# A graph-attention and mixture-of-experts layer on one core: load order, one rstd, tile steps and dense start moved

## The edit

The loads of W1 and W2 move from ScalarE's queue, ahead of all its work, to the queue that loads x, behind x and the first two adjacency blocks; those two no longer wait for the weights. The rstd of chunk 2 is issued after 10 of the 16 stores of the first scatter. Tiles stay off the step behind a count, group 0's begin 2 table positions later, and in the tail tiles come in twos from step 5 rather than 6. Dense halves begin at tail step 9 rather than 6; the mixes of gathered rows keep their steps 15, 17, ... but the last one is not held at the end of the dense steps. The filling matmul in the first tail steps is doubled.

```diff
-    TURN_7, GATE_7, DENSE_0 = C * S + 4, C * S + 6, C * S + 6
+    TURN_7, GATE_7, DOUBLE_0, DENSE_0 = C * S + 4, C * S + 6, C * S + 5, C * S + 9
...
-        n0 = max(n0, ready)
+        n0 = max(n0 + 2 if g == 0 else n0, ready)
...
-                take = 1 if n0 < DENSE_0 or k % 2 else 2
-            elif p in (TURN_X, GATE) or (p == COUNT and ends_group(c - 1)):
+                take = 1 if n0 < DOUBLE_0 or k % 2 else 2
+            elif p in (TURN_X, GATE) or (p in (COUNT, COUNT + 1) and ends_group(c - 1)):
                 take = 0
...  # projected(n) and rows_at(n): DOUBLE_0 in place of DENSE_0
@@ block.sync
-            sp.wait_ge(wff_in, 64)
             load_adj(0)
             load_adj(1)
+            for b in range(FB):
+                sp.dma_start(w1_in[:].rearrange("p (b e f) -> p b e f", b=FB, e=E_N)[:, b],
+                             W1.rearrange("e d (b f) -> d b e f", f=P)[:, b]).then_inc(wff_in, 16)
+            for b in range(FB):
+                sp.dma_start(w2_in[:].rearrange("p (b e d) -> p b e d", b=FB, e=E_N)[:, b],
+                             W2.rearrange("e (b f) d -> f b e d", f=P)[:, b]).then_inc(wff_in, 16)
@@ block.gpsimd
+            RSTD_AT = 5
+            def in_scatter(c):
+                return c == GROUPS[0][-1] + 1
...
                 for i in range(NT[g]):
+                    if i == RSTD_AT and in_scatter(GROUPS[g][-1] + 1):
+                        second_rstd(GROUPS[g][-1] + 1)
...
             for c in range(LAST):
-                second_rstd(c)
+                if not in_scatter(c):
+                    second_rstd(c)
@@ block.scalar
-            (the same four loads of W1 and W2, on this engine's queue)
@@ block.tensor
             def keep_busy():
-                for _ in range(1):
+                for _ in range(2):
...
-                    elif p == COUNT + 1 and ends_group(c - 1):
+                    elif p == COUNT + 2 and ends_group(c - 1):
                         pe.wait_ge(c_rd, group_of(c - 1) + 1)
@@ block.vector
-                    if n == min(DENSE_0 + 9 + 2 * (v - V_TAIL), END):
+                    if n == DENSE_0 + 6 + 2 * (v - V_TAIL):
                         mix(v)
```

More of the change, by code:

```diff
@@ L117, in projected @@
     def projected(n):
-        return [m for m in range(M_T) if STEP_OF[m] + (LAG if C * S - 1 <= STEP_OF[m] < DENSE_0 else 1) == n]
+        return [m for m in range(M_T) if STEP_OF[m] + (LAG if C * S - 1 <= STEP_OF[m] < DOUBLE_0 else 1) == n]
     def half_at(n):
@@ L125, in rows_at @@
     def rows_at(n):
-        return [m for m in range(M_T) if STEP_OF[m] - (3 if STEP_OF[m] <= DENSE_0 else 4) == n]
+        return [m for m in range(M_T) if STEP_OF[m] - (3 if STEP_OF[m] <= DOUBLE_0 else 4) == n]
     def evicted_at(n):
@@ L574, in _ @@
                     scatter(group_of(c))
-            second_rstd(LAST)
+            if not in_scatter(LAST):
+                second_rstd(LAST)
             for g in range(len(GROUPS)):
@@ L589, in _ @@
                 act.dma_start(dst, src).then_inc(gate_in, 16)
[L590 to L595, removed]
             act.wait_ge(wt_ps, 1)
```

## The program it belongs to

```python
# layer 1: attention over a sparse 0/1 adjacency (4096 nodes, D = 128), on h = layernorm(x)
Qn, Kn = cos_normalize(h @ Wq.T), cos_normalize(h @ Wk.T)
att = softmax(where(adj > 0, Kn @ Qn.T, -9e15), axis=1)
x = x + 0.5 * (mask * (att @ h) + (1 - mask) * h) + 0.5 * h     # mask: the row has an edge
# layer 2: 8 experts (128 -> 256 -> 128), the best 2 of each token, on h = layernorm(x)
logits = h @ Wg + bg + bias
combine = softmax of the top 2 logits, placed in 8 columns
y = relu(h @ W1[e] + b1[e]) @ W2[e] + b2[e]                      # for every expert e
x = x + sum over e of combine[:, e] * y[e]
```

## Baseline

| What | Value |
|---|---|
| median of 3 runs (lowest to highest) | 630.13 us (629.45 to 632.63) |
| time of the profiled execution | 631.62 us |
| its span | 629.9 us |
| busy: TensorE, VectorE, ScalarE, GpSimd | 562.5 (89%), 492.0 (78%), 428.6 (68%), 203.6 (32%) us |
| VectorE's one wait for a rstd (L1198 for L521) between 190 and 275 us | 5.1 us |
| GpSimd: chunk 2's rstd (L521) starts, behind the 16 stores of L545 begun at 219.04 | 242.92 us |
| VectorE's low part of one dense half in the tail, L1337 | 0.69 us |
| share of the chain that ended last: TensorE, issue, GpSimd, VectorE | 49%, 22%, 10%, 9% |

### Its profile

One profiled execution on the slowest core, in us unless ns is written; L12 is line 12 of the kernel. 1 busy time (PEld: TensorE's weight loads), 2 busy tenths in 40 slices (PEclk: granted clock), 3 DMA queues, 4 the chain that ended last, 5 costly groups with the idle time before them and its releaser, 6 DMA issues.

```text
span 629.9 us, 18084 instructions
## 1 busy us (share of the span) xinstructions
PE 562.5 (89%) x6821; PEld 432.8 (69%) x6821; DVE 492.0 (78%) x1137; ACT 428.6 (68%) x744; POOL 203.6 (32%) x185
## 2 busy tenths in 40 slices
PE   1465699999999997999999999999999989889972
PEld 0354477777777775777777777777777767667642
DVE  4989677797588885766977897879778978776776
ACT  1468688777777775777777766777777767646751
POOL 4677200020011075000300784503007754511732
PEclk9779899999999998999999999999999999989998
DMA  9800368786435564444344565454445642222343
GB/s 244 299 1 1 122 196 258 226 261 224 142 136 181 183 219 170 172 155 156 130 176 138 168 241 187 153 164 141 174 132 169 221 142 62 66 75 81 87 122 88
DMA packets 67236, 98.59 MB, mean 157 GB/s; under 512 B 4152, under 2 KB 48976, under 8 KB 67152
## 3 DMA queue, kind: packets, MB, share of 16 engines
q1 hardware_dynamic: 58592, 87.83, 42.4%
q0 software_dynamic: 3584, 7.35, 3.8%
q10 hardware_dynamic: 4976, 2.26, 1.5%
HBM read 80.63 MB, written 16.78 MB: 155 GB/s over the span
## 4 chain that ended last, share of the span: by engine, by line
PE 49%; issue 22%; POOL 10%; DVE 9%; DVEq 4%; ACT 4%; ACTq 2%
POOL xs_rows L545 9%; PE ps_o L819 6%; PE ps_o L824 5%; PE ps_o L822 5%; PE ps_s L756 5%; PE ps_s L761 5%; PE ps_s L760 5%; PE ps_s L759 5%; PE ps_y L872 2%; PE ps_y L866 1%; DVEq L1130 1%; PE ps_z L854 1%; ACTq L594 1%; PE ps_y L873 1%; DVE noedge L1047 1%
## 5 line engine op out<-in xcount | busy, mean ns | idle before, releaser
L634 ACT ACTIVATE e_f<-ps_s 128x512 f32<-128x512 f32 x256 | 152.4, 597 | 98.7 <-PE ps_s L761 96.7
L1122 DVE TENSOR_TENSOR e_l<-e_f,e_h 128x1024 bf16<-128x1024 f32 x128 | 159.6, 1247 | 70.0 <-ACT e_h L636 65.1
L819 PE MATMUL ps_o<-xa,e_h 128*128 128x129 f16 x1024 | 181.8, 222 | 0.3
L824 PE MATMUL ps_o<-xa,e_l 128*128 128x129 f16 x1024 | 181.9, 221 | 0.0
L822 PE MATMUL ps_o<-xl,e_h 128*128 128x128 bf16 x1024 | 181.6, 220 | 0.0
L636 ACT ACTIVATE e_h<-e_f 128x1024 f16<-128x1024 f32 x128 | 135.3, 1057 | 4.0
L819 PEld LDWEIGHTS ps_o<-xa,e_h 128*128 128x128 f16 x1024 | 100.5, 98 | 7.9 <-issue 1.7
L822 PEld LDWEIGHTS ps_o<-xl,e_h 128*128 128x128 f16 x1024 | 100.9, 99 | 6.3
L545 POOL DMA_INDIRECT xs_rows<-w_in,idx x56 | 65.3, 1167 | 115.7 <-issue 115.7
L756 PE MATMUL ps_s<-mask_i,noedge 128*128 128x128 bf16 x1024 | 99.3, 220 | 3.1 <-ACT kqh L610 2.4
L824 PEld LDWEIGHTS ps_o<-xa,e_l 128*128 128x128 bf16 x1024 | 100.4, 98 | 0.0
(11 more groups left out here) (206 smaller groups left out, 1026.4 us busy)
## 6 DMA issues: line engine op xcount, KB each, us to landing
adj_in<-in_adj_dram SPq DMA_DIRECT2D x32, 2048.0 KB, 8.9
xs_rows<-xs SPq DMA_DIRECT2D x18, 256.0 KB, 9.0
xs<-xs_rows SPq DMA_DIRECT2D x18, 256.0 KB
ys_rows<-w_in SPq DMA_DIRECT2D x18, 256.0 KB, 2.6
base<-in_x_dram SPq DMA_DIRECT2D x4, 512.0 KB, 6.7
w_in<-in_L_ffn_W_dram ACTq DMA_DIRECT2D x4, 512.0 KB, 9.0
out_dram<-base SPq DMA_DIRECT2D x8, 256.0 KB, 2.9
xs_rows<-w_in,idx POOLq DMA_INDIRECT x56
```

Source lines behind the costliest of these rows:

```text
L634: A.activation(e_f[:, n % 2, b * CH:(b + 1) * CH], ps_s[:, v % 3, :], ACT.Exp, scale=SC).then_inc(e_ok, 1)
L819: M.matmul(ps_o[:, s, 0:D + 1], e_h[:, u, w], tile(xa, j), start=(j == 0 and s % 2 == 0), stop=False, skip_group_check=True)
L824: mm = M.matmul(ps_o[:, s, 0:D + 1], e_l[:, u, w], tile(xa, j), start=False, stop=True, skip_group_check=True)
L1122: V.tensor_tensor(e_l[:, u], e_f[:, n % 2], e_h[:, u], ALU.subtract).then_inc(el_ok, 1)
```

## A guess before measuring

The prediction took four places to matter, each a gap in an order all engines follow: 630.1 - 3.0 (start) - 4.8 (rstd) - 2.0 (count) - 1.0 (tail) = 619.3 us, range 614 to 625.

## Measured

New time over old: 0.9879, so faster.

The changed kernel takes 623.36 us (median; 620.02 to 626.54) where the kernel before, beside it, takes 630.95 us. The ratio is 0.9879 with a 95% interval of 0.9851 to 0.9907: 7.6 us faster. The profiled execution took 623.18 us, its span is 621.4 us.

The account below looks back on a forecast made before the run.

Parts of the forecast that it names:

- The start: Setup on ScalarE and VectorE: without the weight loads ScalarE begins near 8.8 us and the rest follows, about 3 us gained.
- The rstd: Chunk 2's rstd behind 10 stores, not 16: returns TensorE's 3.8 us gap and roughly 1 us of clock, 4.8 us.
- The count: Chunk 7's count, where TensorE loses 2.25 us: keeping the next step free of tiles gives back 2 us.
- The tail: After the main steps: two more tiles and later dense halves, against two mixes no longer both ending the kernel; 1 us gain.
- The other side: Tail grows by three dense-only steps and first rows come late: about 13 us lost against 10 gained, 633 us; slower 0.02.

## Afterwards

### Why the prediction was right in sum and wrong in parts

The forecast was 619.3 us, 614 to 625; the kernel takes 623.36 us, 7.6 us less than before where 10.8 were expected. The main cause of the measured gain is that the saturated steps end 12.2 us earlier in the trace, by three stalls removed (in the start, at chunk 2's rstd, the 1/std that GpSimd computes, and in chunk 7's steps at the count of a group's rows by expert) and by two tiles of routed rows moved from them into the tail; the main cause of the shortfall is that 3 us came back as a new wait for rows, and 4.8 us in a longer tail. Count and tail together were forecast at 3.0 us of gain and came to 0.1 in the two traces (4.9 - 4.8). That the time lies inside the range is owed to the range's width and not to these two terms.

**The start, 3 us expected: right.** The forecast was that without issuing the weights ScalarE starts near 8.8 us, VectorE's first low part comes near 12.5, and the rest follows. It came at 8.79 and 12.18, and with that part alone the kernel took 627.5 us beside 630.3, so 2.8 us reach the end. In that kernel's trace the lead is 2.7 us at step 1 of the 128 and 2.6 at step 127. The share of busy DMA in the first 30 us is 0.95 in both kernels: it is ScalarE's time that was freed, not the transfers. The Trainium skill, "DMA: Bandwidth & Descriptors", section "Issuing engines are not separate DMA queues", says that initiating DMAs on several engines saves only the time of the sequencer that initiates, usually small beside the DMA. The trace agrees on what is saved, with ScalarE done at 4.57 us instead of 12.76; at some 8 us, beside a median of 9.0 us from issue to landing, it was not small here.

**The rstd, 4.8 us expected: the mechanism was right, and the step that failed is that it "returns the 3.8 us gap and roughly 1 us of clock", for good.** The gap of TensorE at chunk 2's rstd did go: step 53 gained 5.2 us, and by step 56 it was 6.7. But the rstd, and 1.34 us of waiting for its input, stand in the same queue ahead of the last six stores, while the steps that use their rows now come 5 us sooner. TensorE waited 2.2 us for the rows, its granted clock was 0.87 of full speed over the 13 us around that wait, and by step 64 3.3 of the 6.7 us were lost. With the rstd put back behind all stores, the kernel was 3.0 us slower by the ratios (2.2 at step 64), not 4.8; its rows were asked for only 1.5 us sooner (243.53 for 245.05), so the early rstd moved the steps by more than the rows. With the first tiles of routed rows another two steps later, TensorE had no hole there, the clock stayed at 1.00 and the kernel was 3.2 us faster (619.5 us): that measures what the late rows took. The prediction had late rows in its sentence on the other side, yet priced them at nothing in its sum. From issuing the last store to asking for the rows took 3.5 us, and 2.8 more until TensorE could use them. The Trainium skill, "DMA: Bandwidth & Descriptors", section "Anatomy of one DMA — SWDGE (gpsimd) path", puts a fixed cost of about 2 us on a DMA that GpSimd issues, most of it waiting for the write to be confirmed. The trace has more than that for GpSimd's last store, 3.5 us.

**The count, 2 us expected: right in kind, and worth somewhat more.** The hole of 2.25 us at chunk 7's count was read correctly, but leaving the step free of tiles also takes two tiles out of chunk 7, which the prediction booked in its tail. The steps behind step 116 gained 4.9 us. With the tiles put back on that step, the tail was 3.0 us shorter (69.9 us for 73.0), so 3.0 of the 4.9 are borrowed from the tail. The kernel then took 626.0 us, 2.6 us more by the ratios, with an interval that overlaps with that of the changed kernel. In kernels whose dense halves begin at tail step 6 the same edit cost 3.5 us (625.5 us for 622.1), with intervals apart. A part of both may be clock: in both profiles the hole came with a granted clock of 0.90 over 17 us, in the kernel before with 1.00.

**The tail, 1 us of gain expected: wrong, it lost 4.8 us.** The tail here is counted from VectorE's division of chunk 7's attention output to its last operation: 68.2 us before, 73.0 after. The prediction weighed dense halves that run alone, bound by latency, against two mixes that no longer both end the kernel. The dense start turned out to matter little: with it back at step 6, the tail was 72.4 us instead of 73.0, and with the two tiles also back, 69.5 instead of 69.9, while executions with the same tail differ by up to 0.9. It is the two tiles that cost most: with them back in chunk 7's steps the tail was 3.0 us shorter. In the changed kernel the last tiles are evicted 50.6 us into the tail, in the kernel before 47.0, and dense work and gathers end 22.4 and 21.2 us after that. The order of the last mixes did change as forecast, which is small beside this. The clock is not the cause: with the moved loads alone (the old tail) and with the first tiles two more steps later (the changed tail) TensorE had full clock to the end of its work in both, and the tails were 67.5 and 72.1 us. With two tiles and dense start both undone, 1.3 to 2.1 us of the growth were still there, and no run explains them.

**The other side** (a tail grown by three dense steps, and late rows, 13 us lost) came about in direction: both losses occurred, at 4.8 and some 3 us, though the later dense start had next to no part in the first. They did not outweigh the gains, which left the steps 12.2 us ahead even with the rows' loss in them.

### What to carry to other kernels

When a result is moved forward within a queue that runs in order, the work behind it is moved back, and the steps it frees bring that work's deadline forward as well: look for the next consumer of the queue and move it too, as the two steps here that were worth 3 us. Work taken off a saturated stage lands in another; price it there before the gap it leaves is booked as gain. The chain of short operations at the start gave its whole gain to the end here (2.7 us at step 1, 2.8 us of the time).

### What the runs showed of the hardware

- Seven profiled executions with the same start stood between 2.7 and 4.1 us ahead of the kernel before at step 1, so a profile alone sizes such a start to no better than 1.4 us.
- The changed kernel's four executions went from 620.02 us at a mean granted clock of 0.987 to 626.54 at 0.970. With the first tiles of routed rows another two steps later, four executions lay within 618.27 to 620.35 us, at 0.980 to 0.983.
- The same hole of about 2 us at chunk 7's count left the granted clock at 1.00 in the kernel before and in the one with the moved loads alone, and came with 0.90 over 17 us in the two kernels that had the tiles put back: a short hole does not always cost the clock.
